# Cross attention and an expert layer on one core: folded query weights, and one written order of steps for all engines

**Profile.** How to read it: one execution, slowest core, us unless ns; L and a number is a source line. 1 busy time by engine, 2 the same in 40 slices (tenths; PEclk the granted TensorE clock), 3 DMA queues, 4 the chain that set the end, 5 groups by cost and what they waited for, 6 DMA issues and landing times.

```text
span 146.4 us, 3033 instructions
## 1 busy us (share of the span) xinstructions
PE 117.7 (80%) x844; PEld 106.5 (73%) x851; DVE 98.6 (67%) x321; ACT 70.2 (48%) x353; POOL 58.3 (40%) x84
## 2 busy tenths in 40 slices
PE   5939599979999997998979947889188999899030
PEld 5826488957799997996969927878088899789020
DVE  5379976477755987859688899898081837666210
ACT  0210181968939291943919317357115186565100
POOL 8429690220142423055520347136303605646610
PEclk9995999999999999999999999999959999999975
DMA  4893999999999000000100001101103322210000
GB/s 120 274 337 84 280 280 276 273 222 295 367 291 298 32 0 0 7 0 0 39 0 4 2 0 37 37 21 41 50 7 76 80 70 63 65 43 14 14 17 7
DMA packets 17610, 15.09 MB, mean 103 GB/s; under 512 B 1256, under 2 KB 14756, under 8 KB 17584
## 3 DMA queue, kind: packets, MB, share of 16 engines
q1 hardware_dynamic: 16528, 13.10, 33.7%
q0 software_dynamic: 672, 1.07, 2.3%
q10 hardware_dynamic: 384, 0.62, 1.6%
HBM read 8.92 MB, written 6.19 MB: 103 GB/s over the span
## 4 chain that ended last, share of the span: by engine, by line
PE 44%; DVE 20%; ACT 18%; issue 10%; DMA 3%; POOL 1%; DVEq 0%; ACTq 0%; POOLq 0%
ACT probs L642 15%; PE bank L804 9%; PE bank L816 8%; PE bank L896 5%; PE bank L714 4%; PE bank L925 4%; PE bank L852 4%; DMA x_tok<-in_x 3%; PE bank L721 3%; DVE q_T L1064 3%; DVE neg_max L1234 3%; PE bank L911 2%; DVE vo L1223 2%; PE bank L870 2%; DVE row_of L1132 1%
## 5 line engine op out<-in xcount | busy, mean ns | idle before, releaser
L642 ACT ACTIVATE probs<-bank,neg_max 128x64 f32<-128x64 f32 x120 | 35.7, 350 | 19.0 <-DVE neg_max L1234 19.0
L538 POOL TENSOR_TENSOR probs<-probs,inv_sum 128x512 f32<-128x512 f32 x15 | 15.6, 1043 | 42.3 <-DVE inv_sum L1260 42.3
L642 ACT ACTIVATION_READ_ACCUMULATOR probs<-bank,neg_max 128x1 f32 x120 | 29.1, 243 | 0.0
L816 PE MATMUL bank<-w_sb,zero_padded 128*128 x104 | 15.2, 293 | 4.4 <-issue 4.0
L896 PE MATMUL bank<-zero_padded,q_T 128*128 128x128 f32 x128 | 16.9, 275 | 2.1 <-DVE q_T L1064 1.5
L612 ACT ACTIVATE zero_padded<-bank,b_stage 128x128 f32<-128x128 f32 x52 | 14.8, 373 | 7.8 <-PE bank L804 7.8
L714 PE MATMUL bank<-normed_T,wq_sb 128*128 128x256 f32 x64 | 17.7, 410 | 0.2 <-ACT normed_T L593 0.2
L925 PE MATMUL bank<-vo,probs_T 128*128 128x128 f32 x128 | 15.9, 277 | 2.1 <-DVE probs_T L1240 2.0
L896 PEld LDWEIGHTS bank<-zero_padded,q_T 128*128 128x128 f32 x128 | 16.8, 192 | 0.9
L925 PEld LDWEIGHTS bank<-vo,probs_T 128*128 128x128 f32 x128 | 14.9, 192 | 3.0 <-issue 2.8
L816 PEld LDWEIGHTS bank<-w_sb,zero_padded 128*128 128x128 f32 x104 | 13.4, 202 | 5.0 <-issue 4.9
(11 more groups left out here) (162 smaller groups left out, 199.1 us busy)
## 6 DMA issues: line engine op xcount, KB each, us to landing
regions<-empty_row SPq DMA_DIRECT2D x1, 4224.0 KB, 21.4
...
vo<-regions SPq DMA_DIRECT2D x15, 66.0 KB, 1.8
...
```

The lines of the kernel that those rows point to most:

```text
L538: pool.tensor_tensor(p, p, inv, ALU.mult).then_inc(signals["normalised"], 1)
L642: last = act.activation(probs[:, n % 2, r, c], score_bank[n % 2][r][:, c], ACT.Exp, bias=neg_max[:, n % 2, r, i:i + 1], accum_out=row_sum[ ...
L816: last = pe.matmul(banks[2 + i % 2][:, 0:D].unsqueeze(1), hidden[:, i % 2, c * P:(c + 1) * P], w2_sb[:, bass.ds(e, 1), c * D:(c + 1) * D], ...
```

**Old kernel.**

- time, median of 3 runs: 148.31 us
- lowest, highest: 147.99, 149.36 us
- span of the profiled execution, first to last instruction: 146.4 us
- PE busy: 117.7 us (80%)
- DVE busy: 98.6 us (67%)
- ACT busy: 70.2 us (48%)
- POOL busy: 58.3 us (40%)

**Reference program.**

```python
q = split_heads(layernorm(x) @ Wq + bq)          # 16 heads of 64
k = split_heads(ctx @ Wk + bk)
v = split_heads(ctx @ Wv + bv)
scores = einsum('bhqd,bhkd->bhqk', q, k) / sqrt(64)
scores = where(mask, -inf, scores)               # True hides a key
attn = softmax(scores)
x = x + join_heads(einsum('bhqk,bhkd->bhqd', attn, v)) @ Wo + bo

h = layernorm(x)                                 # 1024 tokens x 128
probs = softmax(h @ w_gate + b_gate)             # 8 experts
route_p, route_idx = max(probs), argmax(probs)
y = relu(h @ W1[e] + b1[e]) @ W2[e] + b2[e]      # 128 -> 512 -> 128, e = route_idx
x = x + y * route_p
```

**Change tried.** The kernel is programmed anew, and its inputs are laid out on the host so that they load in one piece each (x, W2, Wo and the small vectors by partition, the context tail already transposed).

- **Order.** Two texts, `SHORT` and `FULL`, give one written order for each branch; every engine's `run(order)` walks through the words and does those of its own kinds, in this order. The flag is made first, from the mask alone (also that all query rows have the same mask), and everything else stands behind the branch.
- **Folded queries.** Instead of queries, step G multiplies the query weights with the keys of each head (`wqa_sb[rows, m, 0:D]` times `k_T[rows, m, :]`, 64 rows each), which gives `folded`, and step S multiplies a tile of `normed_T` with four 128-column blocks of `folded` in one 128x512 product. The query bias takes the place of the weights' first row, and the first column of `normed` is 1: since a normalised row sums to zero, the first row is subtracted from the others (step wd, DVE). The mask is added when G is drained (GdD). Values times output weights are step U, on 64 rows and 64 columns each.
- **Steps, by kind.** PE: K keys, G fold, V values, U products, X transposes of normed x, S scores, T transposes of the probabilities, O output, R transposes of the new rows, L router, N ranks, EC and CN counts, MT, MH, MY turn, hidden and result product of an expert tile. ACT: KdA, VdA, UdA, XdA, TdA, RdA drains, ex (eight exponentials with sums) and ew (one wide one), gs, rtA, re. DVE: GdD, VdD, UdD, TdD drains, mx maxima, sb and sm (subtract and sum for ew), iv reciprocals, x1 new rows, bn and ag statistics, ch choose, se, ps, pl place, et early table, lc, lt late table, ns, st, pr, fi of the expert tiles. POOL: co constants, px, pw powers, xb, nm scaling, sc and sr scatters.
- **Routing.** The raw rows are transposed and multiplied with centred router weights (wm, wc), and the deviation is applied to the product. Rows are routed in groups of 4, 2, 1 and 1 token tiles (`GROUPS`). The early table stands behind the first group and hands out three tiles (`EARLY`).
- **Expert tiles.** 13 tiles (`STATIC`) run without a branch; `If(used > i)` follows only after them. DVE adds the scaled bias to the row ahead of the result (pr), so one DVE operation (fi) is left behind the result product.
- **Removed.** Queries and their drains, the mask products, the zero padding, the warm-up products apart from 8 at the start, the transposes of context and bias rows, and the casts of token numbers ahead of the scatters.

```diff
--- before.py
+++ after.py
...
+GROUPS = [[0, 1, 2, 3], [4, 5], [6], [7]]
+NORM_GROUPS = [[0, 1], [2, 3], [4, 5, 6, 7]]
+EARLY_GROUPS = 1
+EARLY = 3
...
+SHORT = """
+ks:0 co:0 K:0 wd:0 wd:1 K:1 KdA:0 bs:0 G:0 KdA:1 bs:1 G:1 GdD:0 V:0 px:0 GdD:1 px:1 GdD:2 K:2 VdA:0 xb:0 GdD:3 U:0 KdA:2
+nx:0 K:3 UdD:1 UdA:0 nx:1 X:0 KdA:3 G:2 bs:2 XdA:0 V:1 GdD:4 px:2 X:1 S:0 XdA:1 GdD:5 G:3 mx:0 VdD:1 ex:0 V:2 GdD:6 U:1
+GdD:7 nx:2 V:3 VdA:2 S:1 VdA:3 dr:0 UdA:2 X:2 iv:0 mx:1 nm:0 S:2 XdA:2 sb:1 UdA:3 S:3 mx:2 ew:1 U:2 mx:3 ex:2 sm:1 S:4
+UdD:4 sb:3 T:0 UdA:5 mx:4 S:5 ew:3 TdD:0 U:3 ex:4 mx:5 sm:3 S:6 iv:1 iv:2 nm:1 O:0 mx:6 UdA:6 iv:3 nm:2 iv:4 T:1 UdA:7
+S:7 sb:5 TdA:1 nm:3 T:2 mx:7 ew:5 S:8 nm:4 TdD:2 ex:6 T:3 mx:8 T:4 sm:5 O:1 iv:5 nm:5 ex:7 iv:6 S:9 TdD:3 nm:6 x1:0 T:5
+mx:9 O:2 bn:0 ex:8 iv:7 S:10 TdD:4 nm:7 T:6 mx:10 O:3 ex:9 iv:8 S:11 nm:8 TdD:5 x1:1 T:7 mx:11 O:4 sb:11 ex:10 iv:9 S:12
+TdD:6 nm:9 bn:1 T:8 mx:12 O:5 ex:12 iv:10 nm:10 S:13 TdD:7 x1:2 S:14 mx:13 bn:2 T:9 ew:11 mx:14 S:15 ex:13 sm:11 O:6
+mx:15 iv:11 iv:12 nm:11 O:7 TdD:8 iv:13 nm:12 wm:0 x1:3 TdA:9 T:10 bn:3 ag:0 O:8 ex:14 nm:13 wc:0 O:9 pw:0 T:11 x1:4
+bn:4 TdA:10 R:0 TdD:11 R:1 R:2 R:3 T:12 RdA:0 iv:14 sb:15 nm:14 T:13 L:0 ew:15 O:10 ch:0 gs:0 O:11 TdA:12 sm:15 se:0 N:0
+TdA:13 ps:0 x1:5 bn:5 ag:1 O:12 pl:0 pw:1 iv:15 EC:0 O:13 et:0 nm:15 T:14 sc:0 T:15 TdA:14 x1:6 R:4 sc:1 R:5 lc:0 TdA:15
+O:14 bn:6 ag:2 RdA:1 sc:2 st:0 L:1 O:15 ch:1 pw:2 gs:1 R:6 sc:3 RdA:2 se:1 N:1 ps:1 pl:1 x1:7 L:2 sc:4 bn:7 R:7 ag:3
+RdA:3 ch:2 pw:3 gs:2 sc:5 se:2 L:3 ps:2 ch:3 gs:3 ps:3 N:2 ns:0 pl:2 MT:0 rtA:0 ns:1 N:3 sc:6 MH:0 pl:3 ns:2 sc:7 st:1
+CN:0 re:0 MT:1 MT:2 lt:0 MY:0 rtA:1 rtA:2 MH:1 st:2 re:1 st:3 MH:2 pr:0 fi:0 MY:1 pr:1 re:2 sr:0 ns:3 ns:4 MT:3 fi:1
+MT:4 MY:2 st:4 rtA:3 sr:1 rtA:4 ns:5 ns:6 MH:3 ns:7 st:5 MH:4 re:3 pr:2 fi:2 pr:3 MT:5 sr:2 MT:6 ns:8 MY:3 rtA:5 st:6
+rtA:6 re:4 ns:9 MH:5 fi:3 pr:4 sr:3 pr:5 MH:6 re:5 st:7 pr:6 MT:7 pr:7 MT:8 MY:4 ns:10 rtA:7 rtA:8 st:8 ns:11 MH:7 re:6
+fi:4 pr:8 sr:4 pr:9 MT:9 MT:10 ns:12 MY:5 rtA:9 st:9 rtA:10 pr:10 MH:8 re:7 fi:5 pr:11 sr:5 pr:12 MT:11 MT:12 MY:6
+rtA:11 st:10 MH:9 re:8 fi:6 sr:6 MY:7 rtA:12 st:11 MH:10 re:9 fi:7 sr:7 MY:8 st:12 MH:11 re:10 fi:8 sr:8 MY:9 MH:12
+re:11 fi:9 sr:9 MY:10 MY:11 re:12 fi:10 sr:10 MY:12 fi:11 sr:11 fi:12 sr:12
+"""
...
+        S0, S1, S2, T0, T1, OUT, W0, WB = banks
+        score_bank = [S0, S1, S2]
+        turn_bank = [T0, T1]
+        key_bank = [S0, S1, S2, OUT]
+        fold_bank = [(W0, WB), (T1, S1), (W0, WB), (T0, S2)]
...
+        product_bank = [(W0, WB), (W0, WB), (W0, WB), (W0, WB)]
...
+            sp.dma_start(mask_pairs[:], mask).then_inc(mask_loaded, 16)
+            sp.dma_start(first_row_pairs[:], mask[0, 0, (SK - TAIL) // 2:SK // 2].partition_broadcast(P)).then_inc(
+                first_row_loaded, 16)
+            sp.dma_start(ctx_T[:], ctx_tail).then_inc(ctx_loaded, 16)
+            sp.dma_start(wk_sb[:, 0:HD // 2], Wk[:, 0:HD // 2]).then_inc(wk_loaded[0], 16)
+            sp.dma_start(wk_sb[:, HD // 2:HD], Wk[:, HD // 2:HD]).then_inc(wk_loaded[1], 16)
+            sp.dma_start(x_tok[:, QT:NT, :], x[:, QT:NT, :]).then_inc(x_loaded[1], 16)
             sp.dma_start(wv_sb[:], Wv).then_inc(wv_loaded, 16)
...
+            sp.wait_ge(empty_made, 2)
+            sp.dma_start(regions.rearrange("(p c t) d -> p c (t d)", p=P, t=CLEAR),
+                         empty_rows[:].rearrange("p t d -> p (t d)").unsqueeze(1).to_broadcast(
+                             [P, REGION_ROWS // (P * CLEAR), CLEAR * ROW])).then_inc(regions_cleared, 16)
...
+            sp.wait_ge(scattered_early, 16 * sum(map(len, GROUPS[:EARLY_GROUPS])))
...
+                        pool.wait_ge(*done(order, "ps", g))
+                        pool.indirect_dma_start(
+                            out=regions, out_offset=bass.IndirectOffsetOnAxis(ap=row_of[:, i:i + 1], axis=0),
+                            in_=token_rows[:, i, :], in_offset=None).then_inc(
+                                scattered_early if g < EARLY_GROUPS else scattered, 16)
...
+                    elif kind == "ex":
+                        act.wait_ge(*done(order, "mx", i))
+                        if i >= PROBS:
+                            act.wait_ge(*done(order, "T", i - PROBS))
+                        for h in range(NB):
+                            c = slice(h * TAIL, (h + 1) * TAIL)
+                            last = act.activation(probs[:, i % PROBS, c], score_bank[i % 3][:, c], ACT.Exp,
+                                                  bias=neg_max[:, i % PROBS, h:h + 1],
+                                                  accum_out=row_sum[:, i % PROBS, h:h + 1])
+                        last.then_inc(ended["ex"], 1)
+                    elif kind == "ew":
+                        act.wait_ge(*done(order, "sb", i))
+                        act.activation(probs[:, i % PROBS, :], probs[:, i % PROBS, :], ACT.Exp).then_inc(ended["ew"], 1)
...
-            def queries(bank, b, m0):
-                for m in range(m0, m0 + 2):
-                    last = pe.matmul(bank[:, (m - m0) * S:(m - m0 + 1) * S], wq_sb[:, m * P:(m + 1) * P],
-                                     normed_T[:, b * S:(b + 1) * S], start=True, stop=True)
-                return last
...
+            warm_up(S0, 8)
+            pe.wait_ge(bad_ready, 1)
+            pe.matmul(OUT[0:1, 0:1], bad[:], ones[:, 0:1], start=True, stop=True).then_inc(flag_filled, 1)
+
...
+                    elif kind == "G":
+                        for r in range(2):
+                            claim(fold_bank[i][r], done(order, "Gd", 2 * i + r))
+                        pe.wait_ge(*done(order, "Kd", i))
+                        pe.wait_ge(*done(order, "wd", i // 2))
+                        for h in range(2):
+                            for r in range(2):
+                                rows = slice(r * DH, (r + 1) * DH)
+                                last = pe.matmul(fold_bank[i][r][:, h * S:(h + 1) * S], wqa_sb[rows, 2 * i + h, 0:D],
+                                                 k_T[rows, 2 * i + h, :], start=True, stop=True)
+                        last.then_inc(ended["G"], 1)
...
+                        for b in range(B):
+                            for h in range(2):
+                                for r in range(2):
+                                    rows = slice(r * DH, (r + 1) * DH)
+                                    last = pe.matmul(product_bank[i][r][h * TAIL:(h + 1) * TAIL, b * D:(b + 1) * D],
+                                                     v_T[rows, 2 * i + h, b * TAIL:(b + 1) * TAIL], wo_sb[rows, 2 * i + h, :],
+                                                     start=True, stop=True)
+                        last.then_inc(ended["U"], 1)
...
+                        pe.matmul(score_bank[i % 3][:], normed_T[:, t * P:(t + 1) * P],
+                                  folded[:, t // QT, 4 * half:4 * half + 4, :].rearrange("p m k -> p (m k)"),
+                                  start=True, stop=True).then_inc(ended["S"], 1)
...
+                        pe.wait_ge(*done(order, "nm", i))
...
+            dve.wait_ge(mask_loaded, 16)
+            dve.tensor_reduce(far[:], mask_pairs[:, :, 0:(SK - TAIL) // 2], AX.XY, ALU.min)
+            dve.wait_ge(first_row_loaded, 16)
+            after(dve.tensor_tensor(differs[:], mask_pairs[:, :, (SK - TAIL) // 2:SK // 2],
+                                    first_row_pairs[:].unsqueeze(1).to_broadcast([P, QT, TAIL // 2]), ALU.not_equal))
+            after(dve.tensor_reduce(differ[:], differs[:], AX.XY, ALU.max))
+            dve.scalar_tensor_tensor(out=bad[:], in0=far[:], scalar=BOTH, in1=differ[:], op0=ALU.is_lt,
+                                     op1=ALU.add).then_inc(bad_ready, 1)
...
+            dve.wait_ge(flag_filled, 1)
+            dve.tensor_scalar(short_flag[:], OUT[0:1, 0:1], 0.0, None, ALU.is_equal).then_inc(flag_ready, 1)
...
+            def choose(g, order, after):
...
+                dve.wait_ge(*done(order, "pw", g))
...
+                dve.wait_ge(*done(order, "L", g))
+                if n == 1:
+                    after(dve.scalar_tensor_tensor(out=logits[:, c, :], in0=raw, scalar=token_rows[:, c.start, RSTD:RSTD + 1],
+                                                   in1=bias, op0=ALU.mult, op1=ALU.add))
+                else:
+                    after(dve.tensor_tensor(logits[:, c, :], raw, wide(token_rows[:, c, RSTD], n), ALU.mult))
+                    after(dve.tensor_tensor(logits[:, c, :], logits[:, c, :], bias, ALU.add))
+                after(dve.tensor_reduce(gate_max[:, c], logits[:, c, :], AX.X, ALU.max))
+                dve.tensor_tensor(centred[:, c, :], logits[:, c, :], wide(gate_max[:, c], n), ALU.subtract).then_inc(
+                    centred_ready, 1)
+                dve.wait_ge(centred_ready, g + 1)
+                after(dve.scalar_tensor_tensor(out=candidates[:, c, :], in0=centred[:, c, :], scalar=0.0,
```

(35 more changed lines are left out.)

1820 lines of the change are left out of this document (835 added, 985 removed).

**Outcome.** Faster: a run takes 18.3% less time than it did.

The changed kernel takes 121.69 us (median, 121.06 to 123.08) against 148.58 for the kernel before beside it: a ratio of 0.817, with a 95% interval from 0.811 to 0.823. The forecast was 113.6 with a range from 105 to 124: the direction and the range held, and the point was 8 us too low. The measured time also lies outside the 109 to 118 that the prediction gave to the forecast's own case. The profiled execution has a span of 119.5 us, where the sum of the prediction gave 111.7.

The account below looks back on a forecast made before the run. The prediction took PE work in attention plus a latency chain behind it as the bound. Its terms, 20.9 + 37.4 + 14.3 + 13.4 + 20.0 + 5.75, gave a span of 111.7 us; with 1.9 added, 113.6, range 105 to 124.

Parts of the forecast that it names:

- the forecast's own case: The prediction's main case, the terms A to F as summed: 113.6 us, own range 109 to 118; chance 0.48.
- rival of full price: G and U cost by columns alone: A grows by 4.4, PE is 5.1 late at S:6, 123.1 us; chance 0.25.
- records that don't overlap: The 64-row products of G and U do not overlap at all: 48.9 us for them, 150.1 in total; chance 0.03.
- the 0.19 of that rival: Each of 14 tiling mode changes around G and U exposes 0.19 us: 2.7 in all, at most 116.3; chance 0.1.
- A: From the start to the first exponential (ex:0): 20.9 us, with the first scores at 19.3.
- B: Exponentials from ex:0 to ex:14, ACT the fullest engine: its list of 35.6 plus 5% for waits, 37.4 us.
- C: From the end of ex:14 to the last new row (x1:7), DVE's list in strict order: 14.3 us.
- D: From the last new row to the first late hidden product, DVE's list then loads: 13.4 us, against 19.65 before.
- E: The ten late expert tiles, with no branch in between: 20.0 us.
- F: The end behind the late tiles, with one of two DVE operations gone: 5.75 us, against 6.05 before.
- The tail is not shortened: D stays at 19.65, as scatters, loads and small DVE operations wait on each other: 119.9 us; chance 0.12.
- packs better: The order runs tighter: ACT without waits, A at 19, C 12.5, D 12, E 18.9: 106 us; chance 0.12.

Follow-up runs that it names:

- e1: Changed kernel with G's and U's products reordered so that consecutive ones use the same rows (for U also columns) of the array: 126.87 us, ratio 0.850.
- e10: Changed kernel with U's products reordered so that neighbours use the same rows and the two column halves in turn: 122.70 us, ratio 0.821.
- e7: Changed kernel with the first x half and second half of query weights moved to SP's queue, behind the first key weights: 119.04 us, ratio 0.801.
- e8: Changed kernel with the ninth bank of exponentials (ex:8) in the split form, DVE adding maximum and sums: 121.06 us, ratio 0.813.
- e2: Changed kernel with count product CN:0 ahead of MH:0 on PE, and DVE's late table ahead of st:1: 119.35 us, ratio 0.802.
- e6: e2 with 18 warm-up products added on PE between R:6 and MT:0 to hold the clock: 119.32 us, ratio 0.803.
- e12: Changed kernel with the edits of e2, e6, e7, e8, the tile count decided early, and MH:3 ahead of MY:2 on PE: 116.28 us, ratio 0.779.
- e9: Changed kernel with the long branch, not taken with these inputs, left out on PE, ACT, DVE and POOL: 119.58 us, ratio 0.802.

**Why the prediction was right, and where its point was off.**

**Direction and main term: right.** The queries and mask products went, and attention shrank by 20.1 us (19.4 in the forecast), three quarters of the gain, with PE as the engine that gave it back: from the first scores to the last new row it is busy for 48.0 us instead of 65.3, and idle for 4.6 instead of 7.3. That PE's work counts there in full, e1 shows up to x1:0. No run takes the folded queries and the new order apart.

**Price of G and U: near in sum.** Taken 10.6, measured 8.8 busy, by two errors of opposite sign: G 4.4 for 3.5, U 4.4 for 7.1. The rival of full price asked for 21.1 and falls, and so does that of records that don't overlap (48.9). For U the rule of the Trainium skill, "TensorE: Matmul & The Clock Gate", Part 3, holds: e1 and e10 show that the neighbours decide. G's trace agrees with it, as its records start in pairs in either order; no run shows G without such pairs. That the mode change drains PE ("TensorEngine Tiling (Array Packing)", Key Properties) is small here: K at 17.98 starts 0.06 before the U ahead of it ends (18.04), where K behind V starts 0.16 before V's end (15.92 to 15.76). A tenth of a us, not the 0.19 of that rival; as the ends of records are modelled, this is rough.

**A failed by 2.4.** The step "the 1.0 MB that K:0 and G:0 need are in by then" took an average rate for an order: by 7.1 us enough had moved (1.27 MB), but shared among loads that were wanted later, and K:0's half was not in. e7 gives 1.9 of it back.

**B: the sum was near, partly by luck, as its reason was wrong.** ACT's list of 35.6 with 5% for waits gave 37.4; 35.3 were measured. But ACT is not the limit of the middle tiles (e8), and PE had no 1.8 us to spare (e1). The cover on which U's price was to lie was not there; U was cheap enough not to need it.

**C was mis-sized by 1.2**: 15.5 for 14.3, DVE busy 11.8 of it. It waits 1.3 us for the first router product, a wait that the prediction names and gives no price, and st:0 takes 1.6 for 0.9, as 1.07 us of idle for its register load stand ahead of it.

**D failed by 2.7.** Its DVE list, the table (2.57 for 2.56) and SP's start (1.3) were right. What failed is "a half clock would cost the early tiles some 2 us, which the late table hides": the table's own input, CN, was queued behind the half-clock MH:0, and DVE waited 1.1 us. With that out of the way, and st:1 behind the table, e2 is 2.2 us shorter at equal start; the half clock then costs 0.2 (e6). The other part is 1.8: rtA:3 ends at 88.37, and MT:4 and MY:2 with its register load stood ahead of MH:3 until 90.21, where the prediction had only handovers. With all of this changed D is 13.0 in e12.

**E was mis-sized by 1.1**, 2.1 us a tile for 2.0. PE idles for 1.0 us of it, 0.8 at once for values of ACT; no run looked further.

**F failed by 2.5**: it counted one DVE operation less and no new wait, and left out what a long second branch costs where all engines leave the first one: 2.3 (e9). The prediction named the price of leaving a branch at 102.63, and missed that the same jump now stood at the end.

**The rivals.** "The tail is not shortened" is out as a whole, though little more than half of D's shortening came (16.1, between 13.4 and 19.65); "packs better" is out too. The sum of the full-price rival was off besides: by the prediction's own prices G:3 and three U cost 6.2 more, so PE would be 4.4 late at S:6 and not 5.1, and the time 122.4. The forecast's case was the right one by its mechanism, with five terms too low and one too high. Its time alone would not show that: 121.69 is nearer to the sums of full price and of the long tail (119.9), which did not come, than to 113.6. That it fell inside the range is owed to the width of the range, not to the terms.
